# A fused layer-norm, mixture-of-experts and attention kernel: seven raw weight buffers for five, the second token tile turned behind the first gate product, and the first attention scores placed between the last expert tiles

**Profiler page.** One profiled execution on the slowest core, in us unless ns is written; L12 is line 12 of the kernel. 1 busy time (PEld: TensorE's weight loads), 2 busy tenths in 40 slices (PEclk: granted clock), 3 DMA queues, 4 the chain that ended last, 5 costly groups with the idle time before them and its releaser, 6 DMA issues.

```text
span 741.5 us, 15019 instructions
## 1 busy us (share of the span) xinstructions
PE 703.1 (95%) x4853; PEld 608.5 (82%) x4853; DVE 628.1 (85%) x1390; ACT 565.7 (76%) x1311; POOL 487.9 (66%) x498
## 2 busy tenths in 40 slices
PE   7869999879999999999999999999999999999985
PEld 7649999758888888888888888888888888888873
DVE  7957777558999999999999999898999899999882
ACT  4635555458888888888888888888898888888861
POOL 5354444148686878778786878686868686868661
PEclk8879999979999999999999999999999999999996
DMA  8324632116162535435353526161708071716001
GB/s 233 101 81 98 156 90 57 38 39 150 43 151 61 123 75 115 98 85 118 72 118 69 127 63 145 39 155 34 168 14 180 10 175 23 161 38 141 5 19 43
DMA packets 53948, 68.78 MB, mean 93 GB/s; under 512 B 7312, under 2 KB 28144, under 8 KB 53872
## 3 DMA queue, kind: packets, MB, share of 16 engines
q1 hardware_dynamic: 51568, 63.09, 36.6%
q0 software_dynamic: 2304, 4.72, 2.7%
HBM read 12.73 MB, written 4.72 MB: 24 GB/s over the span
## 4 chain that ended last, share of the span: by engine, by line
PE 82%; DVE 5%; DMA 3%; POOL 3%; issue 2%; ACT 2%; SPq 1%; DVEq 0%; ACTq 0%; POOLq 0%
PE ps_big L1233 19%; PE ps_mid L1246 16%; PE ps_z L1265 7%; PE ps_z L1266 6%; PE ps_misc L1082 4%; PE ps_misc L1084 3%; PE ps_misc L1083 3%; DMA k_st<-k_parts 3%; PE ps_big L1265 3%; PE ps_big L1266 3%; PE ps_big L1171 3%; PE ps_big L1230 2%; PE ps_z L1194 2%; PE ps_z L1195 2%; PE ps_misc L1100 2%
## 5 line engine op out<-in xcount | busy, mean ns | idle before, releaser
L598 POOL TENSOR_TENSOR probs<-probs,rden 128x1024 f32<-128x1024 f32 (+7 forms) x256 | 290.6, 1148 | 134.3 <-DVE rden L1014 133.3
L1009 DVE TENSOR_REDUCE neg_max<-ps_big 128x1 f32<-128x1024 f32 (+7 forms) x256 | 192.3, 752 | 35.6 <-PE ps_big L1233 31.9
L768 ACT ACTIVATE pT_hi<-ps_mid 128x512 fp32r<-128x512 f32 (+3 forms) x384 | 181.6, 491 | 49.5 <-PE ps_mid L1246 45.2
L1233 PE MATMUL ps_big<-k_st,q_st 128*128 128x512 f32 (+2 forms) x768 | 207.9, 380 | 6.7 <-ACT probs L755 4.3
L1025 DVE TENSOR_TENSOR pT_lo<-ps_mid,pT_hi 128x512 fp32r<-128x512 f32 (+3 forms) x384 | 203.6, 545 | 7.9 <-ACT pT_hi L768 6.9
L755 ACT ACTIVATE probs<-ps_big,neg_max 128x1024 f32<-128x1024 f32 (+7 forms) x256 | 190.0, 742 | 21.0 <-DVE neg_max L1009 18.9
L1246 PE MATMUL ps_mid<-ident,probs 128*128 128x128 f32 x1152 | 176.2, 276 | 4.0 <-DVE pT_lo L1025 2.7
L1246 PEld LDWEIGHTS ps_mid<-ident,probs 128*128 128x128 f32 x1152 | 138.0, 142 | 27.0 <-issue 8.2
L1233 PEld LDWEIGHTS ps_big<-k_st,q_st 128*128 128x128 f32 x768 | 119.7, 195 | 11.4 <-ACT probs L755 4.7
L1265 PE MATMUL ps_z<-pT_hi,v_st 128*128 128x256 f32 x448 | 118.6, 297 | 0.3 <-DVE pT_lo L1025 0.3
L1266 PE MATMUL ps_z<-pT_lo,v_st 128*128 128x256 f32 x448 | 111.7, 281 | 0.0
(11 more groups left out here) (205 smaller groups left out, 1279.0 us busy)
## 6 DMA issues: line engine op xcount, KB each, us to landing
k_st<-k_parts SPq DMA_DIRECT2D x128, 256.0 KB
q_st<-q_parts SPq DMA_DIRECT2D x128, 128.0 KB, 2.3
y_dram<-y_sb SPq DMA_DIRECT2D x40, 64.0 KB
raw_gu<-in_L_ffn_Wg_dram SPq DMA_DIRECT2D x9, 176.0 KB, 3.1
raw_gu<-in_L_ffn_Wu_dram SPq DMA_DIRECT2D x9, 176.0 KB, 3.2
raw_d<-in_L_ffn_Wd_dram SPq DMA_DIRECT2D x9, 128.0 KB, 3.0
res<-in_L_attn_x_dram SPq DMA_DIRECT2D x4, 256.0 KB, 3.8
xn_dram<-xn SPq DMA_DIRECT2D x4, 256.0 KB, 3.0
```

The lines of the kernel that those rows point to most:

```text
L598: pool.tensor_tensor(rows, rows, col.to_broadcast([P, width]), ALU.mult).then_inc(normed, 1)
L768: nc.scalar.activation(pT_hi[:, t:t + 2 * tiles - 1:2, :], ps_mid[:, bank, 0:tiles * P].rearrange("p (t q) -> p t q", t=tiles), ACT.Copy). ...
L1009: nc.vector.tensor_reduce(neg_max[:, n:n + 1], ps_big[:, n % 2, off:off + width], AX_X, ALU.max, negate=True).then_inc(max_done, 1)
L1233: ins = nc.tensor.matmul(ps_big[:, n % 2, c0:c1], w, k_st[half][h][:, part, c0 - off:c1 - off], start=part == 0 and not masked, stop=part ...
```

**Old kernel.**

| what | value |
| --- | --- |
| time, median of 3 (lowest to highest) | 742.21 us (741.68 to 744.53) |
| the profiled execution, its own time | 743.36 us |
| its span in the profile | 741.5 us |
| mean granted PE clock, as a share of full speed | 0.971 |
| busy in the span: PE, DVE, ACT, POOL | 703.1, 628.1, 565.7, 487.9 us |

**Reference program.**

```python
xn = layernorm(x)                       # x [2, 1024, 128] f32
K, Q, V = (einsum('bpd,ihd->biph', xn, W) for W in (W_K, W_Q, W_V))   # 16 heads of 64
s = where(tril, einsum('biph,biqh->biqp', K, Q), NEG_INF)
a = softmax(s / 8)
z = einsum('biph,biqp->biqh', V, a)
attn = einsum('bqf,df->bqd', z_flat, W_O)

probs = softmax(xn @ Wr)                # 9 experts, two picked for each token
w, idx = top_k(probs, 2); w = w / w.sum()
hidden = silu(xn @ Wg[e]) * (xn @ Wu[e])        # 128 -> 352
ffn = sum over the two picks of w * (hidden @ Wd[e])    # 352 -> 128
out = x + attn + ffn
```

**Change tried.** The weights have seven raw buffers: the loads of experts 5 and 6 wait for no buffer, and those of 7 and 8 for the lo parts of 0 and 1; SP still issues them behind the four stores of the normalised tokens. The zeros behind `hid` are written by DVE and no longer by POOL. PE keeps itself busy with 14 matmuls in place of 12 before the gathers land, and with 4 in place of 10 before the expert loop. Only tile 0 is turned ahead of the loop; tile 1 is turned behind the first gate and up product, tile 2 behind the second. DVE splits the down weights of experts 5 and 6 ahead of the first `hidden` and those of 7 and 8 behind it. The first scores of attention are made behind the last `turn_h`, their row maximum ahead of the last two sums; the last down product goes to another PSUM bank and waits for no sum, and the wait for all sums stands ahead of iteration 0 of attention and no longer ahead of its prologue.

```diff
         y_sb = [sb(f"y_sb{j}", [P, D]) for j in range(4)]
-        yg = [sb(f"yg{j}", [P, D]) for j in range(4)]
+        yg = [sb("yg0", [P, D])]
+        early = ExitStack()
+        raw_d6 = sb("raw_d6", [P, MT, D], stack=early)
+        early.close()
+        yg += [sb(f"yg{j}", [P, D]) for j in range(1, 4)]
...
         xg_lo = [sb(f"xg_lo{j}", [P, P], F32R, moe) for j in range(2)]
+        early = ExitStack()
+        raw_gu6 = sb("raw_gu6", [P, 2, I], stack=early)
+        early.close()
...
+        raw_gu += [sb("raw_gu5", [P, 2, I], stack=moe), raw_gu6]
+        raw_d += [sb("raw_d5", [P, MT, D], stack=moe), raw_d6]
...
-        raw_in = [sem(f"raw_in{j}") for j in range(5)]
+        raw_in = [sem(f"raw_in{j}") for j in range(7)]
...
-        RAWS = 5
+        RAWS = 7
+        def y_bank(n):
+            return ps_misc if n == SUBS - 1 else ps_z
...
             load_qkv(0)
-            for e in range(RAWS):
+            for e in range(5):
...
-            for e in range(RAWS, E):
+            for e in range(5, E):
                 load_expert(e)
...
-            for j in range(2):
-                pool.memset(hid[j][:, I:IP], 0.0)
...
-            def sum_y(n):
-
-                dve.wait_ge(down_done, n + 1)
-                wait(dve, y_out[n % 4], 16 * (n // 4))
-                nc.vector.tensor_reduce(y_sb[n % 4][:], ps_z[:, 0:2 * D].rearrange("p (two d) -> p d two", two=2), AX_X, ALU.add).then_inc(y_done, 1)
-
-            split_x(0)
-            split_x(1)
-            for e, part in DVE_LO[8:]:
-                split_weights(e, part)
-            for n in range(SUBS + 2):
-                if n < SUBS:
-                    hidden(n)
-                if n + 2 < SUBS:
-                    split_x(n + 2)
-                if 1 <= n <= SUBS:
-                    split_h(n - 1)
-                if n >= 2:
-                    sum_y(n - 2)
-                weigh(n - 6)
-            dve.wait_ge(acc_zero, 1)
...
+
+            def sum_y(n):
+
+                dve.wait_ge(down_done, n + 1)
+                wait(dve, y_out[n % 4], 16 * (n // 4))
+                nc.vector.tensor_reduce(y_sb[n % 4][:], y_bank(n)[:, 0:2 * D].rearrange("p (two d) -> p d two", two=2), AX_X, ALU.add).then_inc(y_done, 1)
+
+            dve.wait_ge(*lo_done(6, "g"))
+            for j in range(2):
+                nc.vector.memset(hid[j][:, I:IP], 0.0)
+            split_x(0)
+            split_x(1)
+            for e, part in DVE_LO[8:10]:
+                split_weights(e, part)
+            for n in range(SUBS + 2):
+                if n < SUBS:
+                    hidden(n)
+                if n == 0:
+                    for e, part in DVE_LO[10:]:
+                        split_weights(e, part)
+                if n + 2 < SUBS:
+                    split_x(n + 2)
+                if 1 <= n <= SUBS:
+                    split_h(n - 1)
+                if n == SUBS:
+                    row_max(0, 0)
+                if n >= 2:
+                    sum_y(n - 2)
+                weigh(n - 6)
+            dve.wait_ge(acc_zero, 1)
 
...
-                    if kind == "X":
+                    if kind == "X" and (at, b, arg) != (0, 0, "0"):
...
-            keep_warm(ps_z[:, :], 12)
+            keep_warm(ps_z[:, :], 14)
...
                     pe.wait_ge(*lo_done(E - 1, "d"))
-                wait(pe, y_done, n)
+                if n < SUBS - 1:
+                    wait(pe, y_done, n)
                 for mt in range(MT):
                     cols = slice(mt * P, (mt + 1) * P)
                     w = d_w[:, bass.ds(v, 1), mt * 2 * D:(mt + 1) * 2 * D].rearrange("p a c -> p (a c)")
-                    nc.tensor.matmul(ps_z[:, 0:2 * D], hT_hi[n % 2][:, cols], w, start=mt == 0, stop=False, skip_group_check=True)
-                    ins = nc.tensor.matmul(ps_z[:, 0:2 * D], hT_lo[n % 2][:, cols], w, start=False, stop=mt == MT - 1, skip_group_check=True)
+                    nc.tensor.matmul(y_bank(n)[:, 0:2 * D], hT_hi[n % 2][:, cols], w, start=mt == 0, stop=False, skip_group_check=True)
+                    ins = nc.tensor.matmul(y_bank(n)[:, 0:2 * D], hT_lo[n % 2][:, cols], w, start=False, stop=mt == MT - 1, skip_group_check=True)
                 ins.then_inc(down_done, 1)
-
-            turn_x(0)
-            turn_x(1)
-            keep_warm(ps_z[:, :], 10)
-            pe.wait_ge(wlo_pool, len(POOL_LO))
-            pe.wait_ge(*lo_done(E - 1, "g"))
-            loaded = {}
-            for n in range(SUBS + 2):
-                if n < SUBS:
-                    loaded[n] = gate_up(n)
-                if n + 2 < SUBS:
-                    turn_x(n + 2)
-                if 1 <= n <= SUBS:
-                    turn_h(n - 1)
-                if n >= 2:
-                    down(n - 2, loaded.pop(n - 2))
-            pe.wait_ge(y_done, SUBS)
 
...
+            turn_x(0)
+            keep_warm(ps_z[:, :], 4)
+            pe.wait_ge(wlo_pool, len(POOL_LO))
+            pe.wait_ge(*lo_done(E - 1, "g"))
+            loaded = {}
+            for n in range(SUBS + 2):
+                if n < SUBS:
+                    loaded[n] = gate_up(n)
+                if n < 2:
+                    turn_x(n + 1)
+                elif n + 2 < SUBS:
+                    turn_x(n + 2)
+                if 1 <= n <= SUBS:
+                    turn_h(n - 1)
+                if n == 1:
+                    turn_x(3)
+                if n == SUBS:
+                    scores(0, 0)
+                if n >= 2:
+                    down(n - 2, loaded.pop(n - 2))
+
             def turn_probs(p, n, g):
...
-            pe.wait_ge(pads_zero, 1)
...
-                    if kind == "S":
+                    if kind == "S" and (at, b, arg) != (0, 0, "0"):
...
             for p in range(-1, PAIRS + 1):
+                if p == 0:
+                    pe.wait_ge(pads_zero, 1)
+                    pe.wait_ge(y_done, SUBS)
                 iteration(p)
...
```

**Outcome.** The edit saved 1.3% of the run time.

The changed kernel takes 733.58 us against 743.37 us in the same set of runs, a ratio of 0.9868 with a 95% interval of 0.9837 to 0.9899: 9.8 us less (7.5 to 12.1). One of its four executions took 1689 us, which nothing measured here explains, and the ratio leaves it out. Run once more, with six executions, it took 733.76 us, ratio 0.9875 (0.9832 to 0.9918). The profiled execution took 732.96 us, with a span of 730.9 us and a mean granted clock of 0.983 (0.971 before).

A forecast was written before the change was run, and what follows sets the result against it. PE was taken to bound the kernel, but not where the change acts; gains of 6.2 and 3.6 us sum to 9.8, less 1 us for the clock, giving 733.4 us, between 729.5 and 738.

The forecast's parts named there:

- The scores between the last tiles: End of expert loop: first scores move into the last tiles; first exponential starts near 146.1, not 149.71 us: 3.6 us gained.
- The entry into the loop: Ahead of the expert loop: tile 2's gate product starts near 50.2 us and not at 56.39: 6.2 us gained.
- The first steps: Loop entry: DVE's eight splits end about 43.9 us, first product near 44.6, second token split 46.7, third 49.8.
- the step from there to tile 2's product: Loop entry: after the third token split at 49.8 us, tile 2's product starts near 50.2 us.
- The loop runs at its old pace: Expert loop: from tile 2's product on, the old pace holds, keeping the 6.2 us gained.
- What in the entry brings it: Loop entry: seven buffers bring all weights before ACT needs them, then DVE's order counts; 6.2 us gained.
- The 1 us taken off for the clock: Early expert loop: sparse work from 42 to 50 us may let the granted clock fall inside the loop; 1 us off.
- The way to 742 us: First expert tiles: half clock for 10 us costs 5 us, attention's slow stretch as much; chances 0.05 same, 0.02 slower.
- Attention passes the gain through: Attention, behind the expert loop: it is PE-bound, so the 9.8 us sum passes through.

The follow-up runs named there:

- a kernel that is the same up to attention: Kernel before, with eight matmuls that nothing reads behind the second and eight behind the fourth score product of attention: 741.94 us, ratio 0.9991.

**Why the prediction was right, and which of its steps missed.**

The prediction was 733.4 us and the kernel takes 733.6. The main cause of the gain is two shorter stretches on the path, one at either end of the expert loop. From the first gather of tokens to the hidden product of tile 4 it takes 19.1 to 19.3 us, against 23.5 in the profile of the kernel before and 22.5 in that of a kernel that is the same up to attention. From the last hidden product to the first exponential of attention it takes 3.8 us and not 7.9 to 8.0. Together they are 7.4 to 8.4 of the 9.8 us. The total came out right while one of its terms was too large, so that the two times agree to 0.2 us is luck: the forecast gain was 8.8 us from 742.2 us, the measured one 9.8 us from 743.4. (A split below is DVE's writing of the remainder of a weight or of a tile of tokens; a turn is PE's transpose of a tile.)

- **The scores between the last tiles, forecast at 3.6 us.** It is 4.05 us (7.86 to 3.81), the same in both profiles of the changed kernel. With this part alone undone the stage was 7.87 us again and the kernel took 739.75 us, ratio 0.9953. The mechanism was the one forecast: before, two down products and two sums took turns on one PSUM bank, then came scores, maximum and exponential, one behind the other; now the maximum ends at 138.41 us and the last down product at 138.57, and the exponential starts at 138.61.
- **The entry into the loop, forecast at 6.2 us: mis-sized.** It is 3.2 to 4.4 us at tile 4. The first steps were forecast well, counted from the first gather: the row of eight splits done at 5.1 us (4.9 measured), the first product at 5.8 (6.0), the second token split done at 7.9 (8.3), the third at 11.0 (11.4). What missed is the step from there to tile 2's product, forecast 0.4 us later and in fact 1.0 us later (47.48 to 48.52 us): PE first had to turn tile 3 and then sat idle 0.58 us. At tile 2's product 5.1 us were gained in these two profiles (17.6 to 12.4 us behind the first gather). "The loop runs at its old pace" missed too: between tile 2's product and the hidden product of tile 4 it took 5.9 us before and 6.7 and 7.1 in the two profiles of the changed kernel, which gave back 0.8 to 1.2 us. From tile 4 to the last tile the pace is the old one (79.54 us before, 79.59 and 79.89 after).
- **What in the entry brings it: mis-assigned.** The forecast spoke of seven buffers and of DVE's order. The runs show that the gain needs the buffers and fewer of the matmuls that nothing reads. With the buffers alone, ten such matmuls still stood in front of the loop, took 4.37 us, nearly all at half clock, and only 0.5 to 1.5 us were gained at tile 4 (740.46 us, ratio 0.9973, 0.9944 to 1.0002). With the new order and four matmuls but five buffers, nothing was gained (744.92 us, ratio 1.0037). With the whole change but for the order of the first tiles, which was the old one, all of it was gained (18.90 us to tile 4, 733.42 us, ratio 0.9873 beside 0.9875). Beside seven buffers the new order of the tiles is worth nothing that can be measured.
- **The 1 us taken off for the clock.** The fall came where it was feared: the clock stood at half from 44.1 to 47.5 us in the first profile, inside the first tiles, and from 51.0 to 54.4 in the second. No run shows what this fall by itself costs. Half-clock stretches elsewhere moved as well, 30.7 us of the first 165 in the profile before, 13.6 and 27.3 in the two of the changed kernel, and the time hardly followed: the second, with twice the half clock, took 1 us longer. The way to 742 us that was named as the strongest did not come about. Removing the half clock at attention's start from the kernel before, by 16 added matmuls that nothing reads, cut that stretch by 2.2 us in the profile and the timed median by only 0.3 us (ratio 0.9991, 0.9966 to 1.0015).
- **Attention passes the gain through.** It did within 1 to 2 us: from the sixth row maximum of attention to the end 578.7 us before, 580.3 and 578.2 after. In the first profile of the changed kernel its score products waited 7.3 us for the stacked keys' transfers, against 4.4 before; in the second they waited 3.9, so the change doesn't bring this wait.

So 6.2 + 3.6 - 1 = 8.8 us was forecast, and the stages hold 7.4 to 8.4, with 9.8 (7.5 to 12.1) in the timed runs. The 1.4 to 2.4 us between lie within the interval or at its edge; whether they are chance or a lasting effect of fewer half-clock stretches, these runs don't settle. In the profiles of five-buffer kernels the first gather starts at 38.8, 39.5 and 36.2 us, in those of seven-buffer kernels at 36.1, 38.1, 36.1, 38.2 and 37.6, which is no clear difference either. Also open is why the new order with five buffers is 2.7 us slower.

**What to carry to other kernels.**

Matmuls that only keep the clock up cost little as long as the engine would wait anyway: sixteen of them in attention's waits left the time as it was (ratio 0.9991). Once a change takes the wait away they stand on the path, so they have to be cut in the same change: here the buffers were worth 0.5 to 1.5 us at the entry with ten of them, and 3.6 to 4.6 with four. Where one phase ends in a chain of product, sum, product, sum over one bank, start the next phase's first product inside it and give the last product a bank of its own; and time a stage from marks inside it when the total moves by 2 us from run to run anyway. Take the stage of the kernel before from more than one profile too: here its entry moved by 1.0 us, as much as a variant of the change seemed to gain.

**What the runs showed of the hardware.**

**The granted clock in the opening is a matter of chance.** All these kernels give PE the same instructions until the tokens of the tiles are summed, ahead of the first gather. Still that gather started anywhere from 36.1 to 39.5 us. Two profiles of the changed kernel, first the second one and then the first, in windows of 4 us (PEclk is the third number from the end):

```profile
14.00:18.00 4.00, 4.00 (x21) 4.00 (x21) 2.48 (x6) 2.96 (x8) 1.24 (x1) 0.50 0.64 177
18.00:22.00 4.00, 4.00 (x12) 3.20 (x12) 3.07 (x10) 1.77 (x5) 0.00 (x0) 0.50 1.04 282
```

```profile
14.00:18.00 4.00, 3.32 (x22) 3.00 (x21) 3.69 (x11) 2.81 (x8) 1.23 (x1) 0.85 0.68 200
18.00:22.00 4.00, 3.94 (x27) 2.90 (x26) 3.76 (x11) 3.05 (x7) 1.31 (x3) 0.72 1.02 276
```

PEclk is 0.50 (1.2 GHz) throughout in the one; in the other, with means of 0.85 and 0.72, it is 1.00 (2.4 GHz) for somewhat over half of the time. The first gather comes at 38.15 and at 36.08 us, 2.1 us apart. A difference of 2 to 3 us between single profiles of two kernels says nothing, then, until the stage is known in which it arises. The Trainium skill, "TensorE: Matmul & The Clock Gate", section "What's actually happening", says that the monitor behind the clock runs free and doesn't start anew with a kernel. By that rule the opening would differ from run to run as it does here, and the two profiles of the changed kernel, with first gathers at 36.08 and 38.15 us, agree.

**A gather that POOL issues ran long beside DVE's splits.** With no split beside it, one gather takes 0.94 to 0.95 us on POOL. The second gather took 2.66 us in the kernel before and 4.27 in the changed one, and in each it ended 0.8 us after the last of DVE's splits in a row (42.08 and 40.94 us); the six other profiles have the same two durations, 2.66 us with five buffers and 4.26 to 4.27 with seven. That the splits are the cause is read from this timing; no run changed them alone. The first gather ran beside a split of 0.88 us too and took only 1.12 us, so more than the overlap matters. In the changed kernel the second gather, tile 1's, ended at 41.77 us and its tokens were turned at 43.39. Where tile 1 is turned ahead of the loop, PE waited 3.55 us for these tokens (four matmuls, old order) and 5.50 (the buffers alone); in the second case they landed 3.1 us behind the end of the gather, so the splits are only part of that wait. The Trainium skill, "SBUF — State Buffer", section "SBUF: two separate sides", has DVE and GpSimd share a pair of ports by an exclusive lock, held for one whole instruction, which a DVE operation with two inputs in SBUF takes against a GpSimd operation that reads SBUF. The trace agrees in part: 0.94 us became 4.27 beside such splits, but that is a wait across four splits of 0.8 to 0.9 us each and not for one.
